# Products of the identity with the table, into an unread bank, on TensorE in the tails of four layers

### What is the reference?

```python
def scan_fn(x, p):
    W, b, Wa, nw, nb, hW, hb, hnw, hnb = p
    m = x[src] @ W.T + b
    s = x[dst] @ W.T + b
    logit = m @ Wa[:, :HIDDEN].T + s @ Wa[:, HIDDEN:].T
    a = jnp.exp(jax.nn.leaky_relu(logit, negative_slope=0.2))
    n = jax.ops.segment_sum(a, dst, num_segments=n_nodes)
    h = jax.nn.relu(x / jnp.where(n == 0.0, 1.0, n))
    x = _rmsnorm(h + x, nw, nb)
    y = jax.nn.relu(x @ hW.T + hb)
    x = _rmsnorm(x + y, hnw, hnb)
    return (x, None)
```

### What does the change do?

TensorE gets additional products, each of 168 columns with the bfloat16 identity as weights and the bfloat16 table as what moves through. They go to bank 4, which nothing reads in that stretch. 240 of them stand ahead of each layer's tail, 48 ahead of the wait for each further part's first norm, and 48 ahead of each wait for a second norm, apart from the last one of a layer. Before the first of them TensorE waits until VectorE has read all picks of the layer, and in the first layer also for the slots (where VectorE makes the identity in bfloat16). A fourth layer has only the first two kinds.

```diff
+AHEAD = 240
+BETWEEN = 48
...
+            def keep_busy(count):
+
+                for _ in range(count):
+                    nc.tensor.matmul(pb[4][:, 0:3 * HI], ident_bf[:, :], table[:, :, :].rearrange("p r a -> p (r a)"), start=True, stop=True)
+
             def tail_of_layer(k):
 
                 done = 0
+                pe.wait_ge(pick_read, (k + 1) * NCH)
+                if k == 0:
+                    pe.wait_ge(slot_ready, 2)
+                keep_busy(AHEAD)
                 for g in range(len(PARTS)):
+                    if g:
+                        keep_busy(BETWEEN)
                     if g == len(PARTS) - 1:
                         pe.wait_ge(x_ready, 2 * k + 2)
                     else:
...
                     if g:
                         done += 1
                     if g and k < LAYERS - 1:
+                        keep_busy(BETWEEN)
                         pe.wait_ge(part_ready, k * BY_PART + done)
                         turn(*PARTS[g - 1])
                         scalars(k + 1, *PARTS[g - 1])
```

### What does the profiler show before the change?

The page is one execution under the profiler, slowest core; times in us unless marked ns, Lnnn a source line. Parts: engine busy times, 40 slices in busy tenths (PEclk is TensorE's granted clock), DMA queues, the critical chain, the costliest instruction groups (busy, mean ns, idle before and its releaser), DMA issues.

```text
span 4671.4 us, 227804 instructions
## 1 busy us (share of the span) xinstructions
PE 3843.2 (82%) x103291; PEld 3137.0 (67%) x103291; DVE 3633.4 (78%) x4577; ACT 1937.0 (41%) x2437; POOL 946.3 (20%) x810
## 2 busy tenths in 40 slices
PE   5631875949629499999999997998998899999996
PEld 4631774948629467777777776997997566666665
DVE  5974686787875899889889986555555999999996
ACT  5200102001010066666666664664664454554543
POOL 0565667653244151000000000000000000000000
PEclk8975695968858799999999998998998899999998
DMA  6743252633415311111111113553553000000000
GB/s 156 261 140 49 74 168 73 185 109 96 132 22 154 105 57 57 62 57 57 62 57 57 63 54 118 177 176 126 178 178 103 8 11 10 11 10 10 11 10 18
DMA packets 240228, 404.31 MB, mean 87 GB/s; under 512 B 110258, under 2 KB 167860, under 8 KB 239524
## 3 DMA queue, kind: packets, MB, share of 16 engines
q1 hardware_dynamic: 213928, 383.16, 26.5%
q0 software_dynamic: 25472, 10.79, 1.2%
q10 hardware_dynamic: 184, 0.08, 0.0%
HBM read 287.89 MB, written 110.03 MB: 85 GB/s over the span
## 4 chain that ended last, share of the span: by engine, by line
PE 68%; DVE 13%; issue 6%; POOL 4%; DMA 2%; ACT 2%; DVEq 0%; SPq 0%; ACTq 0%
PE psum L1123 19%; PE psum L1096 15%; PE psum L1163 13%; PE psum L930 10%; PE psum L1084 3%; DVE space L1653 2%; POOL gath L628 2%; POOL heads_d L620 2%; PE psum L898 1%; PE psum L886 1%; PE psum L872 1%; PE psum L1172 1%; DVE space L1433 1%; DVE V L1418 1%; PE psum L1007 1%
## 5 line engine op out<-in xcount | busy, mean ns | idle before, releaser
L784 ACT COPY space<-psum 128x784 f32<-128x784 f32 x1184 | 964.2, 814 | 674.8 <-PE psum L1096 673.4
L1096 PEld LDWEIGHTS psum<-space 64*128 64x128 bf16 x56832 | 828.1, 94 | 317.5 <-issue 161.7
L1096 PE MATMUL psum<-space 64*128 64x49 bf16 x56832 | 961.8, 184 | 91.2 <-issue 46.2
L1123 PE MATMUL psum<-space,X 128*64 128x256 f32 x7252 | 1020.4, 392 | 2.5 <-ACT space L784 1.8
L1653 DVE TENSOR_TENSOR space<-space 128x2352 bf16<-128x2352 bf16 x592 | 813.8, 1375 | 0.0
L930 PE MATMUL psum<-table,space 128*128 128x56 bf16 x24300 | 677.3, 189 | 112.2 <-DVE space L1303 76.2
L930 PEld LDWEIGHTS psum<-table,space 128*128 128x128 fp8e4 x24300 | 664.0, 96 | 125.4 <-issue 118.1
L1645 DVE TENSOR_TENSOR space<-space,V 128x2048 bf16<-128x2048 bf16 x592 | 720.2, 1217 | 0.0
L1163 PE MATMUL psum<-space 128*128 128x192 bf16 x7252 | 629.3, 247 | 11.8 <-ACT space L817 11.8
L1300 DVE TENSOR_REDUCE space<-psum 128x1512 f32 (+1 forms) x300 | 518.6, 1731 | 134.7 <-PE psum L930 132.1
L1163 PEld LDWEIGHTS psum<-space 128*128 128x128 bf16 x7252 | 595.7, 98 | 37.6 <-issue 36.8
(11 more groups left out here) (286 smaller groups left out, 2894.3 us busy)
## 6 DMA issues: line engine op xcount, KB each, us to landing
space<-adj_d SPq DMA_DIRECT2D x148, 784.0 KB, 4.3
space<-onehots SPq DMA_DIRECT2D x240, 432.0 KB
adj_d<-space SPq DMA_DIRECT2D x222, 192.0 KB
onehots<-space SPq DMA_DIRECT2D x60, 432.0 KB, 3.2
space<-digit_rows SPq DMA_DIRECT2D x60, 378.0 KB
adj_d<-space SPq DMA_DIRECT2D x74, 208.0 KB
space<-cw_d SPq DMA_DIRECT2D x37, 160.0 KB, 2.3
cw_d<-space SPq DMA_DIRECT2D x4, 1184.0 KB, 13.2
```

The costliest lines, as they stand in the source:

```text
L784: nc.scalar.copy(A[:, h, :, b * P:(b + 1) * P].rearrange("p a (w s) -> p w a s", w=2)[:, :, :, c:c + UC], psum[:, 2 + 2 * (k % 2):4 + 2 * ...
L1096: mm = nc.tensor.matmul(psum[:, 2 + 2 * (k % 2) + w, c * NB:(c + 1) * NB], ohlo[lo:hi, ring, col // 2, :, col % 2], ohw[lo:hi, ring, r, co ...
L1123: mm = nc.tensor.matmul(pb[6][half:half + F, 0:2 * P], X[:, a, :], A[:, 1 - h, a, :], start=(a < 2), stop=(a >= NB - 2))
```

### What were the times without the change?

| | |
|---|---|
| median of three runs | 4672.75 us (4672.15 to 4680.41) |
| the profiled execution | 4673.2 us, its span 4671.4 us |
| PE busy | 3843.2 us (82%), 103291 matmuls |
| DVE busy | 3633.4 us (78%) |
| ACT busy | 1937.0 us (41%) |
| POOL busy | 946.3 us (20%) |
| chain that ended last: L930, L898, L886, L872 | 10%, 1%, 1%, 1% |

### What was expected?

The tails were taken as bound by a ring of short steps on VectorE, TensorE and ScalarE. Layers at +8, +2, +12 and -4 us and three pick stages at -1 us gave +15 us, 4687 us, range 4667 to 4705.

### Faster or slower?

New time over old: 1.0089, so slower.

The changed kernel took 4716.18 us (median of four runs, 4709.02 to 4723.34) against 4675.86 us for the kernel before on the same chip (4672.15 to 4680.41): a ratio of 1.0089, 95% interval 1.0074 to 1.0103, or 40 us more. The profiled execution, the slowest of its four, has a span of 4721.5 us against 4671.4 us before, so the 50.1 us between the two traces are more than the change costs in the median.

What follows compares the result with a forecast made beforehand.

Steps and rivals of the forecast that it cites:

- a price by number: Rival set up for the follow-up runs: each added product costs the same wherever it stands, 25 ns; no chance given.
- The other way that I had named: In the tails: slack where the 48 stand, only faster products count, 5 to 7 us a layer, 4652 us; faster: chance 0.20.
- The price of a burst: 48 added products of 168 columns take 3.6 us, at an estimated 76 ns each; ahead of second norms all on the chain.
- The 48 ahead of a first norm mostly fit into gaps: In the tails, the 48 products ahead of a first norm were claimed to fall mostly where TensorE idles; no size given.
- The gain from the clock: In the tails, added products hold the clock up, so each group of 28 products gives back up to 2.9 us.
- My sums by layer: Gains and costs together: first layer +8, second +2, third +12, fourth -4 us.
- The 240 ahead of a tail: About 20 us of products against 12.8 us of room in the third layer: about 7 us delay; the first layer alike.
- my +8 us for the first layer: First layer's sum of gains and costs, +8 us, with the 240 products said to act much as in the third layer.
- Fourth layer -4 us: Fourth layer's sum, -4 us: its tail ran wholly at clock 0.50, had most to win, and had room for the 240.
- each pick stage -1 us: Each of three pick stages behind a tail starts warm and gets 1 us shorter.

### Why was the prediction right in direction and wrong in size?

The main cause of the measured outcome: the 48 added products ahead of each wait for a second norm stand on the chain of waits, where TensorE had no gap, and much of each burst runs at the lower clock. Alone they cost 32.7 us (ratio 1.0076, interval 1.0059 to 1.0094) of the 40.3 us by which the changed kernel is slower (4716.18 against 4675.86 us, 1.0089). I had forecast 4687 us, +15 us with a range up to 4705 us.

- **Direction and mechanism, right.** The forecast said that TensorE's program order makes the added products hold back the transposes, ScalarE's copies and with them its next square. The chain of the changed kernel has the bursts in just that place, and with only those kept, three bursts of 6.04, 5.13 and 5.30 us made the third tail 16.8 us longer. That 960 products ahead of the tails cost +1.1 us alone, and 432 in this place +32.7 us, rules out a price by number. The other way that I had named, slack where the 48 stand, did not occur; its 4652 us was the sum at 5 us a layer, and the 7 us named beside it would have given 4645 us.
- **The price of a burst, mis-sized: the step that failed.** I took 3.6 us for 48 products, from products at the full clock. That was right only for bursts at granted clock 1.00 (3.65 us). The 18 bursts in the first three tails took 5.3 us each, because the clock had fallen again, or had not yet risen, during the products of the hidden and scalar steps ahead of them, with TensorE busy throughout. Fifteen of them are on the chain of waits, with 74.2 us, 4.9 us each: 20 us more than at my price. The nine ahead of second norms, which I had put at 32.4 us, have 40.1 us of that.
- **"The 48 ahead of a first norm mostly fit into gaps", wrong for two of three.** In the first three tails they fit ahead of the second part, where TensorE had idled 8 to 11 us. Ahead of the third and the fourth it had idled 0.2 to 3.1 us, 10.8 us at the six places together, and the six bursts there are on the changed kernel's chain with 34.1 us. So I estimate some 23 us for a term that I had put at nothing; about half of that would have been there at 3.6 us a burst. With this kind alone the kernel took just 4.8 us more, its tails 4.9, 3.9 and 8.4 us in the trace, as TensorE's own work behind the bursts got shorter too.
- **The gain from the clock, not over-counted in sum, though its groups were unlike my reading.** My sums by layer imply gains of about 10, 9 and 6 us in the first three tails. TensorE's own transposes and products took 187.9 us there before and 151.8 us in the changed kernel: 36 us less (12.6, 14.5 and 8.9 us). Not all of that was on the chain: its bursts less the old gaps (40.1 and 23.3 us) and the 6.5 us that the 240 delayed the third tail make 69.9 us, the tails grew by 43.4 us, so I estimate 26 us of gain there, against 24 us in my sums. The gain did not come evenly from "up to 2.9 us" for each group of 28 (the 3.34 us that I read beside a stretch at 0.67 were themselves at 1.00). Most steadily the transposes right behind a burst gained: groups of 12 to 14 that took about 3 us took 1.9 to 2.2 us from start to end. Other groups went both ways: in the third tail the first 28 products of the hidden step went from 6.24 to 4.13 us and the next 28 from 3.34 to 6.24 us.
- **The 240 ahead of a tail, right for the third layer and wrong for the first.** In the third the transposes started 7.1 us late with the 240 alone, as forecast (about 7 us), and with 140 there the delay was gone (third tail +0.5 us). I had called the first layer alike without reading its rows. TensorE is free at 433.8 us there and its first transposes start at 457.95 us: 24 us of room, and the 240 end 4.5 us early. So that my +8 us for the first layer lies close to the measured +9.5 us is luck: 7 us of it stood for a delay that did not occur, and the longer bursts took its place.
- **Fourth layer -4 us and each pick stage -1 us, both wrong.** I had taken the fourth tail as wholly at 0.50 before, but its first 28 products of the hidden step ran at 0.98 there, in 3.38 us; in the changed kernel they ran at 0.50, in 6.24 us. The tail moved by -0.2 us, and behind each of its three bursts TensorE still waited 2.3 to 4.7 us for VectorE. Its 240 products ended 31 us ahead of its transposes, which started at 0.50 as if the products had not been there. The pick stages became 1.5 to 1.7 us longer; the last products ahead of them ran at the lower clock with and without the change. Why they became longer was not tried, and it may be chance: with only the 240 kept, 140 of them in the third layer, those three stages took 157.7, 156.3 and 159.4 us, against 157.3, 156.5 and 157.4 us before.

By layer I had +8, +2, +12 and -4 us, and -3 us for the picks; the traces have +9.5, +11.8, +22.2, -0.2 and +4.9 us.

The Trainium skill, "TensorE: Matmul & The Clock Gate", section "What's actually happening", describes the throttled state as the default, from which activity releases the array. By that rule, filling TensorE's time should have kept the tails warm. The trace agrees for the 240 products ahead of the third tail, which went from 0.50 to 1.00 while they ran. It does not agree for the products behind: with TensorE's matmul row at 6.21 us busy of 6.30, on 65-row products with 64 columns, the granted clock was 0.50.

### What carries over to other kernels?

Work added to keep an engine warm is ordinary work in its program order: it is free only where the engine demonstrably idles longer than the work takes at the slow clock, and it must be costed at that clock, since it is what pays for the way up. Read the gap ahead of each single place, for every repetition of a stage, before calling two alike. And ask what comes between the burst and the work that is to gain: in this kernel the clock was often down again one group of products later. The added work did make the work behind it faster, by 36 us of TensorE's time, and still lost, as it cost more than that on the chain.

### What did the runs show of the hardware?

- A busy TensorE was not always granted the full clock: 28 float32 products of 64 columns (the third tail's second part) ran without a gap and at 0.50 in the changed kernel (6.24 us), and at 1.00 in the kernel before (3.34 us). The burst of bfloat16 products with 168 columns behind them began at 0.50 too, so that TensorE was busy without a gap at 0.50 from 1080.1 to 1090.0, for 9.90 us.
- The clock of the same work differs between kernels: the 28 products of the third tail's second part took 3.34 us before, 6.24 us with the 240 alone, and 3.96 us with 140 in their place. Each figure is from one trace, so how much of this is the kernel and how much the execution is not shown. A saving read off one such group is not a saving to count on.
- Transposes in float32 showed both levels plainly: in the third tail of the changed kernel six took 1.49 us at 0.50 and 0.89 us at 1.00, behind a burst.
